# Alternating row-half units on TensorE, and a prologue with separate load waits

### Which function is being tuned?

```python
# layer 0
c_proj = silu(c) @ W_mod + b_mod
shift_a, scale_a, gate_a, shift_m, scale_m, gate_m = split(c_proj, 6)
q, k, v = split(modulate(ln(x), shift_a, scale_a) @ W_qkv + b_qkv, 3)
x = x + gate_a * (softmax(q k^T * scale) v @ W_proj + b_proj)
q_c = ln(x) @ W_qc + b_qc
k_c, v_c = split(ln(context) @ W_kvc + b_kvc, 2)
x = x + softmax(q_c k_c^T * scale) v_c @ W_cproj + b_cproj
x = x + gate_m * (gelu(modulate(ln(x), shift_m, scale_m) @ W_mlp1 + b_mlp1) @ W_mlp2 + b_mlp2)
# layer 1
x = x + attn(rope(q), rope(k), v) @ sa_out_w.T           # of adaln(x, emb, ln1)
x = x + attn(rope(q), rope(context @ k_w.T), context @ v_w.T) @ ca_out_w.T   # q of adaln(x, emb, ln2)
x = x + gelu(adaln(x, emb, ln3) @ ffn_w1.T + ffn_b1) @ ffn_w2.T + ffn_b2
```

### Which lines change?

Units "s" and "p" that follow each other on TensorE with opposite row halves are made partners: one round of the first, one of the second, and so on in turn. The tables MERGE and PLACES are replaced by others. In the prologue the small loads are split: the identity and the bias rows have semaphores of their own, and ScalarE computes its exponential ahead of issuing the column loads. VectorE makes the masks ahead of the silu, and turns the biases out before the first norms. Context and its weights are loaded before w_qkv0, by SyncE.

```diff
+def partners(order):
+    first, of = None, {}
+    for st in order:
+        if st[0] in ("s", "p"):
+            if first and row_half(first) != row_half(st):
+                of[first], first = st, None
+            else:
+                first = st
+        elif st[0] in ON_TENSOR:
+            first = None
+    return of
...
 MERGE = (
-    (0, 2), (1, 2), (2, 2), (3, 2), (2, 1), (1, 2), (2, 1), (3, 1), (0, 1), (3, 1), (0, 1), (1, 2), (3, 2), (2, 2), (0, 1), (3, 1),
...
+    (1, 2), (2, 2), (1, 1), (3, 2), (0, 2), (3, 1), (2, 1), (0, 1), (2, 1), (0, 1), (1, 1), (3, 1), (0, 2), (1, 2), (3, 2), (2, 1),
...
             load(0)
             sp.dma_start(w_mod[:, :, 0:2 * D], cols(ins["w_mod0"])[:, :, 0:2 * D]).then_inc(first_mods, 16)
+            sp.dma_start(ctx_in[0], ins["ctx"][0]).then_inc(ctx_loaded[0], 16)
+            load_weights("w_kvc0")
             load_weights("w_qkv0")
             for b in range(1, SLOTS):
+                sp.dma_start(ctx_in[b], ins["ctx"][b]).then_inc(ctx_loaded[b], 16)
                 load(b)
             for dst, src in rest_of_mods:
                 sp.dma_start(dst, src).then_inc(rest_mods, 16)
-            load_weights("w_kvc0")
...
             a.dma_start(silu[:, 0, :, :], ins["condT"].rearrange("(k p) b -> p k b", p=P)).then_inc(cond_load, 16)
+            a.dma_start(ident[:], ins["ident"]).then_inc(ident_load, 16)
+            for dst, src in mod_rows_of:
+                a.dma_start(dst, src).then_inc(mod_rows_load, 16)
+            act.wait_ge(cond_load, 16)
+            a.activation(silu[:, 1], silu[:, 0], ACT.Exp, scale=-1.0).then_inc(pro_exp, 1)
             for dst, src in by_cols:
                 a.dma_start(dst, src).then_inc(cols_load, 16)
-            for s in per:
-                a.dma_start(ctx_in[s], ins["ctx"][s]).then_inc(ctx_loaded[s], 16)
-            act.wait_ge(cond_load, 16)
-            a.activation(silu[:, 1], silu[:, 0], ACT.Exp, scale=-1.0).then_inc(pro_exp, 1)
             act.wait_ge(cols_load, 16 * len(by_cols))
...
-            dve.wait_ge(cols_load, 16 * len(by_cols))
+            dve.wait_ge(ident_load, 16)
             by_half = ident[:].rearrange("p (j a n) -> p a j n", a=2, n=HD)
...
             last.then_inc(masks_ready, 1)
...
+            dve.wait_ge(pro_exp, 1)
+            d.tensor_scalar(silu[:, 2], silu[:, 1], 1.0, None, ALU.add).then_inc(pro_dve, 1)
...
+            for st in ahead:
+                stage(st)
+
+            dve.wait_ge(cols_load, 16 * len(by_cols))
...
                         last = t_.matmul(ps[:, i, :], q[s][quarter(j), m, t * P:(t + 1) * P], k[s][quarter(j), m].rearrange("p a n -> p (a n)"),
                                          start=True, stop=True, tile_position=(32 * j, 0))
+                    fills(last, key)
+                    yield
...
                         last = t_.matmul(ps[0:P if c == SELF else S, i, n * N:(n + 1) * N], keys, lifted[s][m][quarter(j), h, :],
                                          start=True, stop=True, tile_position=(32 * j, 0))
-                fills(last, key)
+                    if n == 1:
+                        fills(last, key)
+                    yield
...
-            pe.wait_ge(cols_load, 16 * len(by_cols))
+            pe.wait_ge(ident_load, 16)
+            pe.wait_ge(mod_rows_load, 16 * len(mod_rows_of))
             t_.transpose(psum[:, 6, 0:2 * MODS], mod_rows, ident[0:2 * MODS, 0:2 * MODS]).then_inc(bias_turned, 1)
...
-                elif st[0] == "s":
-                    scores(*st[1:])
+                elif st[0] in ("s", "p"):
+                    if st in PARTNER:
+                        for _ in zip_longest(unit_of(st), unit_of(PARTNER[st])):
+                            pass
+                    elif st not in PARTNER.values():
+                        for _ in unit_of(st):
+                            pass
```

More of the change, by code:

```diff
@@ L1 @@
 from contextlib import ExitStack
+from itertools import zip_longest
 import numpy as np
@@ L160 @@
 PLACES = (
-    "012013201203102602460241260241026014214602642640126043640460462406340646032460360404260246023403460106450140625260523234"
-    "026701624023460246201426402342354205264014620454010420123204320120123232301201020430623042306204320642014620106241246142"
-    "064204562406204626026016204212614624623462024164206720462426416402645014602562602045064230461021321643146216402043602463"
-    "012306412604154213232304234024632010216420120462067426426016014267240461026043670430642602640124604206232604304600467012"
-    "406426742072402246014264204501264106420674570240672360426701426120312640236023452306306450146201501012320432063230120632"
-    "046704610642067601264064262406456042064602064065420430460460264026412612460462026430304630641260245042604267450264010462"
-    "40624026102460234630461230642643610245010101012301010101010"
+    "012013012304142046142046201260124062072406420642602346026426043046306404640260463043604602642063406760425206740260401046"
+    "120364126026410621064062145402614206740241624501264501406210230120102320123423240324602643602643246240323406704261624126"
+    "406742624062304204620645204605206202601206402562046724602620601426045234062502062564605230461230136401304616430463640130"
+    "423064524026051062450101420461026432323462012364201462402463236423246016401624506240264162462156204624067246024024201234"
+    "620640146214624462036426020120643246012406723641062456023643260423064234623642304610246701706101012320623010126456245450"
+    "260124604212601264360346340230462406042624062467042164264624062403643603642063016402346024104216421612406232406342346026"
+    "43067306230467236402634063523462301064102101232323010101010"
 )
+ON_TENSOR = ("ln", "k", "q", "v", "maxT", "proj", "up", "down", "ctx_k", "ctx_v", "context", "gate_rows", "mods", "pv")
 def row_half(st):
     return st[5] % 2
+def partners(order):
[9 more added lines that the diff above has]
+    return of
 class Places:
@@ L216, in assign @@
         name = st[0]
-        if name in ("ln", "k", "q", "v", "maxT", "proj", "up", "down", "ctx_k", "ctx_v", "context", "gate_rows", "mods"):
+        if name in ON_TENSOR and name != "pv":
             banks.give(st)
@@ L250 @@
 BANKS, PROBS, NMAX = assign(ORDER)
+PARTNER = partners(ORDER)
 def build(nc, ins, out):
@@ L348, in build @@
         halved, normed, max_lifted = slots("halved"), slots("normed"), slots("max_lifted")
-        cond_load, cols_load, rows_load, first_mods, rest_mods, w_ln_load = (
-            sem("cond_load"), sem("cols_load"), sem("rows_load"), sem("first_mods"), sem("rest_mods"), sem("w_ln_load"))
+        cond_load, ident_load, mod_rows_load, cols_load, rows_load, first_mods, rest_mods, w_ln_load = (
+            sem("cond_load"), sem("ident_load"), sem("mod_rows_load"), sem("cols_load"), sem("rows_load"), sem("first_mods"), sem("rest_mods"), sem("w_ln_load"))
         w_load = {name: sem("load_" + name) for name in ("w_qkv0", "w_kvc0", "w_layer0", "w_layer1", "w_mlp1")}
@@ L402, in cols @@
             return ap.rearrange("(k p) n -> p k n", p=P)
-        by_cols = [
-            (ident[:], ins["ident"]),
+        mod_rows_of = [
             (mod_rows[0:MODS], ins["b_mod0"][0:6 * D].rearrange("(r p) -> r p", p=P)),
             *((mod_rows[MODS + i * 2 * KT:MODS + (i + 1) * 2 * KT], ins[f"b_ln{i}"][0:2 * D].rearrange("(r p) -> r p", p=P)) for i in range(SITES)),
+        ]
+        by_cols = [
             (b_qk[:], ins["b_qk_cols"]), (b_qc[:], ins["b_qc_cols"]), (b_kc[:], ins["b_kc_cols"]),
@@ L451, in weights_of @@
             return None
-        first_stage = [st[0] for st in ORDER].index("xhat") + 1
+        names = [st[0] for st in ORDER]
+        first_stage = names.index("xhat") + 1
         ahead, rest = ORDER[:first_stage], ORDER[first_stage:]
@@ L937, in _ @@
             last.then_inc(consts_ready, 1)
-            dve.wait_ge(pro_exp, 1)
-            d.tensor_scalar(silu[:, 2], silu[:, 1], 1.0, None, ALU.add).then_inc(pro_dve, 1)
-            dve.wait_ge(pro_dve, 1)
-            d.reciprocal(silu[:, 1], silu[:, 2]).then_inc(pro_dve, 1)
-            dve.wait_ge(pro_dve, 2)
-            d.tensor_tensor(silu[:, 3], silu[:, 0], silu[:, 1], ALU.mult).then_inc(pro_dve, 1)
-            for st in ahead:
-                stage(st)
-            dve.wait_ge(cols_load, 16 * len(by_cols))
+            dve.wait_ge(ident_load, 16)
             by_half = ident[:].rearrange("p (j a n) -> p a j n", a=2, n=HD)
@@ L956, in _ @@
             last.then_inc(masks_ready, 1)
-            dve.wait_ge(masks_ready, 1)
-            for h in range(2):
-                for to, frm in ((b_k_masked, b_qk[:, KT:2 * KT]), (b_kc_masked, b_kc[:])):
-                    last = d.scalar_tensor_tensor(to[:, h, :], frm, mask[:, h:h + 1], unit[:, h:h + 1].to_broadcast([P, KT]), ALU.mult, ALU.add)
-            last.then_inc(masks_ready, 1)
+            dve.wait_ge(pro_exp, 1)
+            d.tensor_scalar(silu[:, 2], silu[:, 1], 1.0, None, ALU.add).then_inc(pro_dve, 1)
+            dve.wait_ge(pro_dve, 1)
```

(27 more changed lines are left out.)

### What did one profiled run look like?

How to read it: one execution, slowest core, us unless ns; L and a number is a source line. 1 busy time by engine, 2 the same in 40 slices (tenths; PEclk the granted TensorE clock), 3 DMA queues, 4 the chain that set the end, 5 groups by cost and what they waited for, 6 DMA issues and landing times.

```text
span 846.1 us, 16271 instructions
## 1 busy us (share of the span) xinstructions
PE 812.1 (96%) x6505; PEld 589.5 (70%) x6505; DVE 607.2 (72%) x1167; ACT 441.8 (52%) x755; POOL 209.7 (25%) x249
## 2 busy tenths in 40 slices
PE   3999999999999999999999999999999999989998
PEld 3765578678867566677778666677777766665887
DVE  4587886775688899974853788976867788989700
ACT  1437744754345666577154657566432566557421
POOL 5111322332221213222120212323322221232300
PEclk9999997999999999999999999999999999999999
DMA  9720003000000000001000000000000000000000
GB/s 309 256 102 2 2 5 108 6 26 25 26 1 26 1 2 2 9 2 33 26 1 26 14 1 5 5 10 2 1 1 1 1 1 2 2 1 2 1 26 25
DMA packets 17233, 23.11 MB, mean 27 GB/s; under 512 B 4115, under 2 KB 13312, under 8 KB 17160
## 3 DMA queue, kind: packets, MB, share of 16 engines
q1 hardware_dynamic: 15624, 21.67, 7.7%
q10 hardware_dynamic: 1536, 0.41, 0.2%
HBM read 19.95 MB, written 2.13 MB: 26 GB/s over the span
## 4 chain that ended last, share of the span: by engine, by line
PE 80%; DVE 12%; issue 4%; ACT 2%; DMA 1%; POOL 1%; ACTq 1%; DVEq 0%; POOLq 0%
PE psum L994 21%; PE psum L1137 13%; PE psum L1092 10%; PE psum L1063 8%; PE psum L1116 7%; PE psum L1126 6%; PE psum L1003 3%; PE psum L986 3%; DVE hT L856 2%; DVE nmax L834 2%; PE psum L1069 2%; DVE hT L838 2%; PE psum L1078 2%; ACT probs L668 2%; PE psum L1144 2%
## 5 line engine op out<-in xcount | busy, mean ns | idle before, releaser
L668 ACT ACTIVATE probs<-psum 128x1024 f32<-128x1024 f32 (+1 forms) x192 | 188.0, 1021 | 106.6 <-PE psum L1092 105.9
L834 DVE TENSOR_REDUCE nmax<-psum 128x4 f32<-128x1024 f32 (+1 forms) x192 | 201.3, 1078 | 53.4 <-PE psum L1063 36.4
L994 PE MATMUL psum<-xT,w_up 128*128 128x256 f32 x512 | 117.8, 382 | 0.3 <-DVE vc L788 0.3
L1137 PE MATMUL psum<-w_down,hT 128*128 128x256 f32 x512 | 113.4, 380 | 0.4 <-DVE x L877 0.4
L994 PEld LDWEIGHTS psum<-xT,w_up 128*128 128x128 f32 x512 | 95.2, 190 | 19.1 <-issue 5.8
L1137 PEld LDWEIGHTS psum<-w_down,hT 128*128 128x128 f32 x512 | 96.6, 190 | 15.0 <-issue 1.4
L1063 PE MATMUL psum<-hT,q 32*128 32x512 f32 x512 | 102.6, 631 | 3.2 <-DVE hT L838 1.1
L685 ACT ACTIVATE hT<-psum,b_up 128x256 f32<-128x256 f32 x128 | 53.4, 471 | 88.8 <-PE psum L994 88.7
L571 POOL TENSOR_TENSOR xhat<-xhat,q 128x512 f32<-128x512 f32 x32 | 41.5, 1298 | 174.9 <-ACT xhat L655 174.9
L1116 PE MATMUL psum<-probs,v 128*32 128x256 f32 x1024 | 67.7, 385 | 1.2 <-ACT probs L668 1.1
L877 DVE TENSOR_TENSOR x<-psum,x 128x512 f32<-128x512 f32 x32 | 22.0, 687 | 64.3 <-PE psum L1137 53.5
(11 more groups left out here) (113 smaller groups left out, 1223.9 us busy)
## 6 DMA issues: line engine op xcount, KB each, us to landing
gates<-gates_dram SPq DMA_DIRECT2D x8, 512.0 KB, 3.7
x<-in_x SPq DMA_DIRECT2D x8, 256.0 KB, 4.9
w_up<-in_w_up SPq DMA_DIRECT2D x2, 1024.0 KB, 8.3
w_down<-in_w_down SPq DMA_DIRECT2D x2, 1024.0 KB, 10.8
out<-x SPq DMA_DIRECT2D x8, 256.0 KB, 2.1
w_qkv<-in_w_qkv SPq DMA_DIRECT2D x2, 768.0 KB, 8.4
probs<-in_w_mod SPq DMA_DIRECT2D x1, 1024.0 KB
w_kvc<-in_w_kvc SPq DMA_DIRECT2D x2, 512.0 KB, 10.5
```

The costliest lines, as they stand in the source:

```text
L668: reads(a.activation(probs[0:rows, buf, at:at + 2, :], two(full(act, key))[0:rows], ACT.Exp, scale=SCALE), key)
L834: reads(d.tensor_reduce(to, src, AX.X, ALU.max, negate=True), key)
L994: last = t_.matmul(ps[:, m * N:(m + 1) * N], w[:, kk, at + m * P:at + (m + 1) * P], xT[s][:, kk, :], start=(kk == 0), stop=(kk == KT - 1))
L1137: last = t_.matmul(ps[:, t * D:(t + 1) * D], hT[s][:, f, t * P:(t + 1) * P], w_down[l][:, f, :], start=(f == 0), stop=(f == FT - 1))
```

### What were the times without the change?

| what | value |
|---|---|
| time, median of 3 | 847.71 us (847.47 to 848.62) |
| the profiled execution's own time | 848.16 us |
| its span | 846.1 us |
| TensorE (PE) busy | 812.1 us, 96% of the span |
| VectorE busy | 607.2 us, 72% |
| ScalarE busy | 441.8 us, 52% |
| GpSimd busy | 209.7 us, 25% |
| chain that ended last | PE 80%, DVE 12%, issue 4% |
| mean granted TensorE clock | 0.994 |

### What happened to the run time?

The edit saved 1.2% of the run time.

The changed kernel takes 837.40 us (median of 4, 837.23 to 838.25) against 848.16 us for the kernel before, run beside it: ratio 0.9876, 95% interval 0.9855 to 0.9896, some 10.7 us less.

The account below looks back on a forecast made before the run. The prediction took TensorE, busy 812.1 us, to bound the kernel. It summed 847.7 - 4 (prologue) - 1 (alternation), with the order of stages at zero, to 842.7 us, range 833 to 849.

Parts of the forecast that it names:

- The step on the order of stages: New order of stages on TensorE: could raise or lower the number of units standing alone; sign unreadable, counted as zero.
- price of a lone unit: Score and weight units on TensorE: each unit that stands alone costs some 0.5 us more than in a pair.
- The step on the prologue: Start of TensorE: modulation products some 5 us earlier, of which an estimated 4 us reaches the first steady transposes.
- the two reasons that the prediction gave for losing some of the gain: Prologue: first x slots queue behind context and its weights; ScalarE still waits for late column loads; gain 4 us.
- The step on the alternation: Pairs of score or weight units: opposite row halves already overlap, so at most a tenth of a microsecond a pair, 1 us.

### Why was the prediction right in its total and wrong in its terms?

**The main cause.** The kernel gained because its new tables, the order of stages and the banks that go with it, let TensorE wait less and pack the 32-row units of attention a little better. With the new prologue in both and no alternation in either, the new tables alone took the kernel from 846.45 to 838.51 us, 7.9 of the 10.7 us. From the first steady transpose on, the changed kernel is 10.8 us shorter: 7.3 us of it in score and weight units (221.1 to 213.8 us), 4.9 us in visible waits (14.4 to 9.5 us), 2.0 us in the narrow modulation products, with 3.4 us given back in other stages. The 2.0 us are no saved work. TensorE's clock was at its 1.2 GHz level for some 10 us before and some 7 us after, which is 1.7 us in all, and executions of one and the same kernel differ by as much.

**Inside the 7.3 us of the units.** As an estimate, each run of neighbouring units is set against the shortest run of the same make-up in the traces, at full clock (a make-up that occurs once counts as unstalled). By that the new tables saved 2.4 us through the make-up of the runs, which is packing, and 3.3 us through stalls inside the runs, which no row shows as idle time: four pairs of cross weight units took 1.60 to 2.02 us before the change in place of about 1.05, each with its second unit waiting for another engine's read, and none of 25 such pairs took over 1.13 us after it. The alternation gave 1.4 us. Whether the order or the banks removed the stalls isn't known, since no run changes one without the other.

**Why packing counts at all.** With 18 pairs of units pulled apart on TensorE and nothing else moved, the kernel took 26.7 us more. One self-attention unit alone held TensorE for 1.06 us and a pair for 1.08 us, so a lone unit costs about as much as two. (As the third of a run it costs less: three self-attention units in a row mostly took 1.92 us, 0.84 us more than a pair.) "Different tiles can execute LdWeights and Matmul in parallel", says the Trainium skill (TensorEngine Tiling (Array Packing), Key Properties). This case's trace agrees: 16 instructions on four row quarters took 1.15 us, 8 on two of them 1.13 us.

**The step on the order of stages** failed. The prediction said that the order could go either way and put it at zero, without counting. It was the main term, about 8 us. Its price of a lone unit, some 0.5 us more than in a pair, was right: 1.06 us against half of 1.08. The count was missing. The new order leaves 38 units without a partner against 44, which is 3 us at that price, and the sign could have been read from the two tables. The waits, 14.4 us of short ones in the kernel before and the stalls inside its pairs, were in the sum with nothing at all.

**The step on the prologue** failed. It held that modulation products 5 us earlier would bring the steady transposes 4 us earlier. The products did come 5.7 us earlier, and the transposes 0.34 us later (18.57 against 18.23 us). They wait for VectorE, which has to normalise four slots: it takes the statistics of two only behind the masked biases and the modulation sum, and those of the others behind x loads that land late. With the prologue alone put into the old kernel the transposes came 1.0 us earlier and the time was 846.45 against 848.70 us, a ratio of 0.9986 whose interval reaches 1.0004. In the changed kernel, loading the four x first and doing all four norms ahead of masked biases and sum brought the transposes to 16.02 us and the time to 834.60 us: the expected gain had gone to VectorE's order and the landing of x.

Of the two reasons that the prediction gave for losing some of the gain, the loads were right in kind. The last three x landed at 9.1, 9.8 and 11.3 us before the change, at 11.3, 12.8 and 13.8 us after it, and at 6.8, 7.5 and 9.0 us with the four x first. After the change the first context and its weights stand ahead of w_qkv0, the other contexts between the x loads. The Trainium skill (DMA: Bandwidth & Descriptors, Issuing engines are not separate DMA queues) says that transfers issued by different engines share the same DMA engines. No run here moved the context loads alone, so none shows their share. The other reason, ScalarE waiting for the column loads, wasn't it: the chain of waits to the transposes goes through an x load and VectorE. (The issues that the exponential no longer stands behind are nine, not ten.)

**What the prologue does do** is serve the new order. With the new tables behind the old prologue the transposes started only at 21.38 us and the time was 842.28 us; with both, 18.51 us and 838.51 us. So the prologue brought them 2.9 us earlier with the new tables and 1.0 us earlier with the old ones, and the terms don't simply add, as the prediction's sum did. In the times this is 3.8 against 2.3 us, a difference within the noise.

**The step on the alternation** was right. The prediction argued that units of opposite halves overlapped already when issued one after the other, and counted 1 us. It set a pair of cross units beside a lone self unit; like beside like says the same. With the alternation taken back alone the changed kernel took 838.51 us against 837.40 us, and a pair of self weight units took 1.09 us without it and 1.08 us with it. Put alone into the old kernel it made it slower, 850.80 against 848.70 us (ratio 1.0028, interval 1.0008 to 1.0047), which the prediction had not considered.

So the total was inside the range by luck, through two errors of opposite sign: 4 us credited to a start that gave nothing, and about 8 us of order left out.

### What carries over to other kernels?

A small unit that uses half of the array's rows costs about what two cost, if no partner of the opposite half follows it: count the lone ones in an order before judging it, and price each at half a pair (here 0.5 us) above its cost with a partner. Look for stalls inside groups too, by comparing groups of the same work: a pair that took 2.02 us beside one of 1.05 us showed no idle time. An earlier prologue is worth only what reaches the first steady product, so follow the chain through the engine that prepares its input; here the norms on VectorE and the x loads that they wait for, not TensorE's own loads, were the gate. Judge an order and its prologue together: with the old prologue the new order's transposes started 2.9 us later.

### What did the runs show of the hardware?

TensorE's clock fell while it was fully busy. Windows of the kernel before, then of the changed one (busy us of PE, PEld, DVE, ACT, POOL, then granted clock, DMA share, GB/s), during and behind 48 instructions that move 8 columns each:

```profile
120.00:125.00 5.00, 5.00 (x48) 4.58 (x40) 4.76 (x7) 0.84 (x2) 1.22 (x1) 1.00 0.00 0
125.00:130.00 5.00, 5.00 (x28) 5.00 (x27) 3.15 (x8) 0.00 (x0) 1.28 (x2) 0.56 0.01 2
130.00:135.00 5.00, 5.00 (x26) 3.52 (x29) 1.67 (x7) 1.33 (x4) 0.90 (x2) 0.50 0.68 215
135.00:140.00 5.00, 5.00 (x50) 3.69 (x46) 3.07 (x6) 3.27 (x6) 0.00 (x0) 0.91 0.67 223
```

```profile
125.00:130.00 5.00, 5.00 (x34) 3.81 (x34) 3.72 (x11) 1.44 (x5) 2.13 (x3) 0.57 0.48 133
130.00:135.00 5.00, 5.00 (x31) 3.99 (x33) 2.11 (x5) 2.95 (x5) 1.26 (x1) 0.74 0.81 290
135.00:140.00 5.00, 5.00 (x60) 3.53 (x52) 4.21 (x12) 2.97 (x5) 0.90 (x2) 1.00 0.08 16
```

The engine shows no idle time in any of them, yet the clock goes to 0.50, the 1.2 GHz level. It falls in both while the engine works through the narrow products, and the second group of them runs mostly at the low level before and mostly at the high one after. TensorE's timelines, before and then after:

```profile
122.66 4.15 PE L1144 MATMUL psum<-silu,w_up 128*128 128x8 f32 x32
126.66 3.56 PE L1144 MATMUL psum<-silu,w_down 128*128 128x8 f32 x16
```

```profile
120.53 3.64 PE L1178 MATMUL psum<-silu,w_up 128*128 128x8 f32 x32
124.03 2.02 PE L1178 MATMUL psum<-silu,w_down 128*128 128x8 f32 x16
```

The dip is shorter after the change: between 125 and 140 us the missing clock adds up to 2.2 + 2.5 + 0.45 = 5.2 us before and 2.2 + 1.3 = 3.5 us after, 1.7 us without any work being saved. No run moves the narrow products alone, so it isn't shown that they cause the dip. Nor is it shown that the new order shortens it: over the executions of the kernel before, the mean granted clock ranges from 0.992 to 0.997. A second dip, in the kernel with the alternation alone, came behind a TensorE wait of 1.20 us.

A wait inside a pair of units can stay out of TensorE's idle time: the pair at 339.33 us of the kernel before took 2.09 us with no idle time on TensorE's row, and the wait shows on its weight loads alone (0.35 us at 340.33 us).
